# A decoder's first-attention output projection: quantisation, turn, projection and norm sums of four of eight token tiles placed inside the scan stage

### Which function is being tuned?

```python
# x: (4, 256, 256), ctx: (4, 256, 128)
x = x + L0_attn(layernorm(x))          # 16 heads of 16, causal; every projection is a BitLinear
x = x + L0_xattn(ctx, layernorm(x))    # selective scan over ctx, 16 states, gated by layernorm(x)
x = x + L0_ffn(layernorm(x))           # ternary weights, quantised relu^2
x = x + L1_attn(layernorm(x)); x = x + L1_xattn(layernorm(x), ctx); x = x + L1_moe(layernorm(x))

def bitlinear(x, w):                   # per tensor ternary weights, per token 8 bit activations
    sw = 1.0 / clip(mean(abs(w)), 1e-05, None)
    wq = clip(round(w * sw), -1.0, 1.0) / sw
    sx = 127.0 / clip(max(abs(x), axis=-1, keepdims=True), 1e-05, None)
    xq = clip(round(x * sx), -128.0, 127.0) / sx
    return einsum('bse,oe->bso', xq, wq)

# in L0_xattn, with z = layernorm(x) turned to channels first:
state = state * dA + (d * u) * b       # over 256 steps
y = einsum('bdn,bn->bd', state, c)
y = (y + D * u) * silu(z)
```

### What does the change do?

For the first four tiles (batches 0 and 1) the scales are taken in slot 19, rounded on ScalarE in slots 20 and 21, made integers in slot 22, turned by TensorE at the end of slot 23 into the bank of the attention's output, copied by ScalarE into a buffer of their own (XQTF), and projected in slots 29 and 31 into one bank; X += projection is in slot 29 and right after the loop, and there the first half's sums for its norm. Tiles 4 and 5 have their scales in slot 29, tiles 6 and 7 at the end. After the loop the order changes on all engines: the attention output of pair group 14 stands behind the first half's statistics; the first half's gates are made ahead of the contexts; the projections of the second half are added after the first half's second sums; the first half's second norm, its turn and its low part stand ahead of the second half's gates. Banks of the projections and contexts change, and eight filling matmuls ahead of the feed-forward stage are dropped.

```diff
-EARLY, LAST = range(6), range(6, 8)
+FIRST, THIRD, LAST = range(4), range(4, 6), range(6, 8)
-WO_BANKS = (0, 1, 4, 5)
+WO_BANKS = (1, 1, 4, 5)
-CONTEXT_BANKS = ((6, 7), (2, 3))
+CONTEXT_BANKS = ((2, 3), (6, 7))
+        XQTF = LATER[:, 4 * CUT:4 * CUT + 512].bitcast(BF16).rearrange("p (k n) -> p k n", k=KD)
 # GpSimd, after the scan
             roots(1, 0, 4)
             squares(0)
-            roots(2, 4, 4)
+            roots(2, 0, 4)
             squares(1)
             squares(2)
-            squares(3)
-            roots(3, 0, 4)
-            for u in range(4, 7):
+            roots(3, 4, 4)
+            for u in range(3, 7):
                 squares(u)
             roots(4, 4, 4)
             squares(7)
 # ScalarE, in the slots
-                    if s == 29:
-                        att_rounds(EARLY[3:])
+                if m in (20, 21):
+                    act.wait_ge(ev("scales"), 3)
+                    att_rounds(FIRST[:2] if m == 20 else FIRST[2:])
+                if m == 23:
+                    act.wait_ge(ev("xq_t"), 4)
+                    act.activation(XQTF.rearrange("p k n -> p (k n)"), bank[O_BANK][:].bitcast(BF16), ACT.Copy
+                                   ).then_inc(ev("xqt"), 1)
                 if m == 29:
-                    act.wait_ge(ev("scales"), 3)
-                    att_rounds(EARLY[:3])
+                    act.wait_ge(ev("scales"), 4)
+                    att_rounds(THIRD)
 # ScalarE, after the scan
-            act.wait_ge(ev("o_mm"), NPAIR // 2)
             for k in range(KD):
-                act.wait_ge(ev("xq_t"), 3 + k)
-                act.activation(XQT[:, k, 0:6 * P], bank[DECAY_BANKS[k]][:].bitcast(BF16)[:, 0:6 * P], ACT.Copy
+                act.wait_ge(ev("xq_t"), 5 + k)
+                act.activation(XQT[:, k, 4 * P:6 * P], bank[DECAY_BANKS[k]][:].bitcast(BF16)[:, 4 * P:6 * P], ACT.Copy
                                ).then_inc(ev("xqt"), 1)
-            act.wait_ge(ev("xq_t"), 5)
-            act.activation(XQT[:, 0, 6 * P:], bank[2][:].bitcast(BF16)[:, 6 * P:], ACT.Copy).then_inc(ev("xqt"), 1)
-            context(0)
-            context(1)
             gates(0)
-            context(2)
-            gates(1)
-            context(3)
+            for u in range(4):
+                context(u)
-            act.wait_ge(ev("gated"), B)
-            for u in range(4, 7):
+            high(2, 0)
+            context(4)
+            gates(1)
+            for u in range(5, 8):
                 context(u)
-            high(2, 0)
-            context(7)
 # VectorE
+            def attention_scales(tiles):
+                ts = slice(tiles[0], tiles[-1] + 1)
+                dve.wait_ge(ev("on0"), 2 * (tiles[-1] + 1))
+                levels(ATT, tiles).then_inc(ev("scales"), 1)
+                own(dve.tensor_scalar(co[:, ts], si[:, ts], swi[:, 3:4], None, ALU.mult))
+            def project_out(i):
+                dve.wait_ge(ev("wo_mm"), i + 1)
+                for j in range(2):
+                    t = 2 * i + j
+                    ins = dve.scalar_tensor_tensor(X[:, t, :], bank[WO_BANKS[i]][:, j * D:(j + 1) * D],
+                                                   co[:, t:t + 1], X[:, t, :], ALU.mult, ALU.add)
+                return ins
+            def first_norm(n, tiles):
+                ts = slice(tiles[0], tiles[-1] + 1)
+                dve.wait_ge(ev("root"), n)
+                dve.scalar_tensor_tensor(nt[:, ts], mv[:, ts, 0], -1.0, ny[:, ts], ALU.mult, ALU.mult
+                                         ).then_inc(ev("ln1"), 1)
                 read_out(m)
-                if m == 31:
-                    attention_out(14)
                 if m == 29:
-                    dve.wait_ge(ev("on0"), 12)
-                    levels(ATT, EARLY).then_inc(ev("scales"), 1)
+                    attention_scales(THIRD)
+                    project_out(0)
                 for n in MAXIMA_AT[m]:
                     maxima(n)
+                if m == 19:
+                    attention_scales(FIRST)
+                if m == 22:
+                    dve.wait_ge(ev("rounded"), 4 + len(FIRST))
+                    integers(ATT, FIRST, 1)
 ...
-            dve.wait_ge(ev("rounded"), 4 + len(EARLY))
-            integers(ATT, EARLY, 1)
+            own(project_out(1))
+            pool_root(sums(halves[0]), 0, 4)
+            attention_out(14)
+            dve.wait_ge(ev("rounded"), 4 + len(FIRST) + len(THIRD))
+            integers(ATT, THIRD, 1)
+            first_norm(1, halves[0])
             attention_out(NPAIR // 2 - 1)
             dve.wait_ge(ev("on0"), NPAIR // 2)
             quantise(ATT, LAST, 1)
-            # (the projection sums, statistics and norm products of both halves stood here)
+            own(dve.tensor_scalar(co[:, 6:], si[:, 6:], swi[:, 3:4], None, ALU.mult))
+            for k in range(KD):
+                xqt_out(8, k, DECAY_BANKS[k], slice(6 * P, TOK))
 ...
             gate(range(B // 2))
             add_gated(range(B // 2))
             pool_root(sums(halves[0]), 0, 4)
+            project_out(2)
+            own(project_out(3))
+            dve.wait_ge(ev("root"), 2)
+            normalise("ln", halves[0])
+            pool_root(sums(halves[1]), 4, 4)
+            first_norm(3, halves[1])
+            low(2, 0)
             gate(range(B // 2, B))
-            dve.wait_ge(ev("root"), 3)
-            normalise("ln", halves[0])
             add_gated(range(B // 2, B))
             pool_root(sums(halves[1]), 4, 4)
             dve.wait_ge(ev("root"), 4)
-            low(2, 0)
             normalise("ln", halves[1])
 # TensorE, in the slots
+                if g == 10:                       # in values(g)
+                    pe.wait_ge(ev("xqt"), 3)
+            def first_half_turned():
+                pe.wait_ge(ev("on0"), 10)
+                for k in range(KD):
+                    for t in FIRST:
+                        if k == 0:
+                            pe.wait_ge(ev("xq"), T + t + 1)
+                        ins = pe.transpose(bank[O_BANK][:].bitcast(BF16)[:, k * 512 + t * P:k * 512 + (t + 1) * P],
+                                           XQ[1][:, t, k * P:(k + 1) * P], identb[:])
+                    ins.then_inc(ev("xq_t"), 1)
+            def project(i):
+                rows = XQTF if i < 2 else XQT
+                for j in range(2):
+                    t = 2 * i + j
+                    for k in range(KD):
+                        ins = mm(bank[WO_BANKS[i]][:, j * D:(j + 1) * D], rows[:, k, t * P:(t + 1) * P], W0T[:, 3, k, :],
+                                 k == 0, k == KD - 1)
+                ins.then_inc(ev("wo_mm"), 1)
 ...
+                if m == 29:
+                    project(0)
+                if m == 31:
+                    pe.wait_ge(ev("cm"), CREDIT + 31)
+                    project(1)
 ...
+                if m == 23:
+                    first_half_turned()
 # TensorE, after the scan
-            transpose_xq(T, EARLY, DECAY_BANKS[0])
+            transpose_xq(T, THIRD, DECAY_BANKS[0])
             pe.wait_ge(ev("exp0"), 2 * NPAIR)
-            keep_clock(4, 2)
-            # (the projections of all eight tiles and contexts 0 to 2 stood here)
+            keep_clock(4, KT_BANK)
+            context(0)
+            pe.wait_ge(ev("xqt"), 5)
+            transpose_xq(T, LAST, DECAY_BANKS[0])
             turned_gates(0)
             turned_gates(1)
-            context(3)
-            turned_gates(2)
-            turned_gates(3)
+            pe.wait_ge(ev("xqt"), 7)
+            pe.wait_ge(ev("on0"), NPAIR // 2)
+            pe.wait_ge(ev("cm"), CREDIT + 32)
+            project(2)
+            project(3)
+            for u in range(1, 4):
+                context(u)
 ...
-            for u in range(4, 7):
+            transpose_xn(2, 0)
+            context(4)
+            turned_gates(2)
+            turned_gates(3)
+            for u in range(5, 8):
                 context(u)
-            transpose_xn(2, 0)
-            context(7)
             pe.wait_ge(ev("ck_out"), 7)
-            keep_clock(8, 6)
```

More of the change, by code:

```diff
@@ L888, in context @@
                 t, q = u // 4, u % 4
+                if u in (4, 6):
+                    act.wait_ge(ev("gated"), u - 2)
                 act.wait_ge(ev("cv_mm"), u + 1)
@@ L1130, in quantise, with xqt_out @@
                 integers(src, tiles, n)
-            def xqt_high(n, b, cols):
+            def xqt_out(n, k, b, cols):
                 dve.wait_ge(ev("xq_t"), n)
-                dve.tensor_copy(XQT[:, 1, cols], bank[b][:].bitcast(BF16)[:, cols]).then_inc(ev("xqt"), 1)
+                dve.tensor_copy(XQT[:, k, cols], bank[b][:].bitcast(BF16)[:, cols]).then_inc(ev("xqt"), 1)
             for name in ("cm", "scan"):
@@ L1158, in _ @@
             dve.tensor_scalar(T2f, T2f, MAGIC + 1, MAGIC - 1, ALU.min, ALU.max).then_inc(ev("w0_bound"), 1)
-            xqt_high(2, 1, slice(0, TOK))
+            xqt_out(2, 1, 1, slice(0, TOK))
             def queries_keys(i):
```

(12 more changed lines are left out.)

### What does the profiler show before the change?

How to read it: one execution, slowest core, us unless ns; L and a number is a source line. 1 busy time by engine, 2 the same in 40 slices (tenths; PEclk the granted TensorE clock), 3 DMA queues, 4 the chain that set the end, 5 groups by cost and what they waited for, 6 DMA issues and landing times.

```text
span 394.0 us, 6133 instructions; the slowest of 8 cores (385.0 to 394.0 us)
## 1 busy us (share of the span) xinstructions
PE 328.3 (83%) x2140; PEld 229.4 (58%) x2140; DVE 280.7 (71%) x591; ACT 236.5 (60%) x434; POOL 196.8 (50%) x183
## 2 busy tenths in 40 slices
PE   5899648597888898888688678887879897999997
PEld 2344235476666675666454336665766686985674
DVE  0789999579999999999957868998652336425231
ACT  2757996267676777667755775994447326632221
POOL 8255699669999999999302672774000000000000
PEclk9899985989999999999999998999989998999999
DMA  8912969964567956644000140005595220000000
GB/s 189 321 49 59 247 191 212 250 200 159 161 194 138 315 136 172 184 140 161 2 0 3 32 181 2 0 2 221 203 323 215 101 115 0 1 2 0 2 0 13
DMA packets 16272, 48.23 MB, mean 122 GB/s; under 512 B 2473, under 2 KB 3538, under 8 KB 14834
## 3 DMA queue, kind: packets, MB, share of 16 engines
q1 hardware_dynamic: 16242, 47.84, 40.6%
HBM read 43.40 MB, written 4.44 MB: 121 GB/s over the span
## 4 chain that ended last, share of the span: by engine, by line
PE 43%; DVE 25%; ACT 12%; DMA 7%; issue 5%; SPq 4%; POOL 4%; DVEq 0%; ACTq 0%; POOLq 0%
PE bank L1518 31%; PE decays L1518 6%; DVE DA L1254 4%; DVE XNT L1254 4%; ACT decays L764 4%; DMA QST<-q_parts 3%; DVE bank L1231 3%; DMA CTXP<-ctxT_dram 2%; DVE rm L1372 2%; SPq L390 1%; DMA k_parts<-QK 1%; SPq L394 1%; DVE stats L1087 1%; POOL ny L612 1%; PE decays L1957 1%
## 5 line engine op out<-in xcount | busy, mean ns | idle before, releaser
L580 POOL TENSOR_TENSOR scan_mem<-DTU,QTC 128x1024 f32<-128x1024 f32 x32 | 75.8, 2369 | 4.3 <-DMA QTC<-rows_b 3.5
L612 POOL TENSOR_TENSOR ny<-nv,halves_down 128x4 f32<-128x4 f32 (+1 forms) x8 | 7.2, 904 | 107.1 <-DVE nv L1096 107.0
L1518 PE MATMUL bank<-KST,QST 128*128 128x128 f32 (+1 forms) x128 | 30.6, 330 | 22.3 <-DVE bank L1231 12.7
L764 ACT ACTIVATE decays<-UD,A 128x510 f32<-128x510 f32 x64 | 41.4, 681 | 2.8 <-DVE XNT L1254 2.5
L1254 DVE TENSOR_TENSOR_SCAN DA<-decays,scan_mem 128x1024 f32<-128x1024 f32 x16 | 36.5, 2283 | 2.4 <-ACT decays L764 2.3
L1254 DVE TENSOR_TENSOR_SCAN XNT<-decays,scan_mem 128x1024 f32<-128x1024 f32 x16 | 36.5, 2283 | 1.8 <-issue 1.4
L1518 PEld LDWEIGHTS bank<-KST,QST 128*128 128x128 f32 x128 | 21.4, 210 | 27.3 <-DVE bank L1231 13.3
L1745 PE MATMUL bank<-identf,PROD 128*128 128x128 f32 x256 | 34.3, 278 | 0.0
L1518 PE MATMUL bank<-QST,KST 128*128 128x512 f32 x64 | 27.9, 436 | 2.7 <-ACT PRT L781 1.3
L1745 PEld LDWEIGHTS bank<-identf,PROD 128*128 128x128 f32 x256 | 29.4, 144 | 0.8
L781 ACT ACTIVATE PRT<-bank 128x512 f32<-128x512 f32 x21 | 12.6, 598 | 27.4 <-PE bank L1518 27.4
(11 more groups left out here) (371 smaller groups left out, 878.5 us busy)
## 6 DMA issues: line engine op xcount, KB each, us to landing
QTC<-rows_b SPq DMA_DIRECT2D x16, 512.0 KB, 5.2
LATER<-rows_b SPq DMA_DIRECT2D x15, 352.0 KB, 4.7
KST<-k_parts SPq DMA_DIRECT2D x32, 128.0 KB, 2.6
QST<-q_parts SPq DMA_DIRECT2D x32, 128.0 KB, 2.9
WEA<-we_dram SPq DMA_DIRECT2D x4, 768.0 KB, 10.0
WQ<-wq_dram SPq DMA_DIRECT2D x1, 2048.0 KB, 7.6
UD<-wo_dram SPq DMA_DIRECT2D x1, 2048.0 KB, 8.4
X<-x_dram SPq DMA_DIRECT2D x1, 1024.0 KB, 7.9
```

Of the source, the lines that this page charges most:

```text
L580: pool.tensor_tensor(DBU[:, m % 2].rearrange("p (k n) -> p k n", k=KD), DTU[:, :, cs], BROW[:, m % 4].unsqueeze(1).broadcast_to([P, KD, 51 ...
L612: pool.tensor_tensor(ny[:, t0:t0 + tiles], nv[:, t0:t0 + tiles], halves_down[:, 0:tiles], ALU.pow).then_inc(ev("root"), 1)
L764: ins = act.activation(DAP[:, 2 * k:2 * k + 2, 1:], DT[:, k, half * 512:half * 512 + 512].rearrange("p (b l) -> p b l", b=2)[:, :, 1:], AC ...
L1518: return pe.matmul(o, l, r, start=start, stop=stop)
```

### What were the times without the change?

| what | value |
|---|---|
| time, median of 2 (lowest to highest) | 395.43 us (394.15 to 396.71) |
| the profiled execution's own time | 395.69 us |
| its span on the slowest core (core 1) | 394.0 us |
| spans of the 8 cores | 385.0 to 394.0 us |
| granted TensorE clock, by core | 0.965 to 0.982 of full speed |
| busy share of the span | PE 83%, DVE 71%, ACT 60%, POOL 50% |

### What was expected?

VectorE was taken to pace the scan stage (busy 9.61 of 10 us), added work lengthening it almost one for one. 2.8 + 2.4 + 1.7 - 2.1 - 5.4 - 3.5 = -4.1 us: 395.4 becomes 391.3 us, between 387.0 and 396.5.

### Did it help?

New time over old: 1.0217, so slower.

| | before | changed kernel |
|---|---|---|
| time, median | 395.48 us (10 runs) | 404.01 us (11 runs, 401.88 to 405.18) |
| ratio | | 1.0217, 95% interval 1.019 to 1.0244 |
| spans of the 8 cores, one execution | 385.0 to 394.0 us | 394.7 to 403.4 us |
| median of the core spans | 389.0 us (8 spans) | 398.7 us (96 spans, 12 executions) |
| scan of slot 10 to scan of slot 31, each core | 89.7 us (one core 90.7) | 97.7 to 100.3 us |

The kernel became 8.5 us slower where 4.1 us faster was forecast. The distances in the table are differences of start times in the traces of all cores. They say where the time went: all of it into the scan stage, and the tail behind it, which was to become about 7 us shorter, stayed about as long as it was.

A forecast was written before the change was run, and what follows sets the result against it.

The forecast's parts named there:

- the cost of the scales and integers of four tiles: Scan stage, VectorE: splitting the scales and putting four integer conversions (0.22 us each) inside slot 22 adds about 2.8 us.
- strongest way to the other side: TensorE, in order, stalls in slots 23 to 24, late attention output 5.4 us late; nothing won, ending near 398 us.
- 5.4 for the first half's chain: Tail: first half's projection sums, statistics, root and norm product run while the last pairs finish, saving 5.4 us.
- 3.5 for the low part: Tail: first half's low part no longer stands behind the second half's root, a wait of 3.54 us saved.
- 2.1 for ScalarE's rounding: Rounding leaves the chain: 1.57 us between the last exponentials and 0.5 us in slot 29, about 2.1 saved.
- 2.4 and 1.7 that come back: Tail costs: last values wait for the delayed attention output, about 2.4 us; second half's root wait, about 1.7 us.

### Why was the prediction wrong?

The forecast was a gain of 4.1 us: the scan stage 2.8 us longer, the tail behind it 6.9 us shorter. Measured was a loss of 8.5 us. Below, a slot is the distance from one scan on VectorE to the next, and the last scan is that of slot 31.

- **The main cause: `tensor_scalar` operations of VectorE with their tensors in SBUF waited for GpSimd.** The step that failed is the cost of the scales and integers of four tiles, priced at about 2.8 us net in the scan stage from rows taken where GpSimd was idle (integers: 1.29 us for six tiles behind the loop). The stage became 9.6 us longer (slot 19 to slot 31, 61.6 us against 52.0 in the slowest cores). GpSimd multiplies nearly all the time there (busy 9.79 of 10 us in the kernel before), and two operations on four columns took 0.45 and 2.19 us, each ending 0.03 us behind a GpSimd multiply, and four integer conversions 3.33 us instead of 0.9. With the same work on a PSUM operand they took 0.17, 0.22 and 1.42 us; the median distance from the scan of slot 10 to that of slot 31, which had grown from 89.7 to 99.1 us, fell to 93.8, and the median core span from 398.7 to 393.5 us. Eight four-column operations added to the kernel before cost 9.6 to 13.4 us read from SBUF, and 0.3 us (in two cores 1.0 and 1.3) read from PSUM.
- The Trainium skill has this rule in "SBUF — State Buffer", section "Who interferes with whom": `tensor_scalar` between SBUF tensors can take the ports that VectorE shares with GpSimd, whoever comes first keeps them for its whole instruction, and `tensor_reduce` does not contend. The trace agrees: the held operations ended with the multiplies, and the reduction of 1024 columns took 1.21 us beside running multiplies in all eight cores, as long as the first row maximum over 1024 columns, which had GpSimd idle beside it.
- **A second part of the same term: TensorE.** Twice it starved while it waited for the late maxima: it did 0.08 us of work in 4.5 us and 0.62 in 3.9 us, and then ran at a granted clock of 0.50 (1.2 GHz) for 4.6 and 5 us; slot 21 took 4.96 us instead of 3.71 and slot 24 6.19 instead of 5.00. With the PSUM operands slot 24 took 5.00 to 5.17. The forecast named such a stall as its strongest way to the other side, near 398 us, but put it down to the order of integers, turn and copy on TensorE; it was a consequence of VectorE's delay.
- What remains with PSUM operands is about 4.1 us: 2.1 in slot 19 (the work proper; 1.9 of the forecast 2.8), about 1.0 in slot 22, and up to 1.3 in slot 21. That slot was long where TensorE's clock had fallen: 4.70 to 4.97 us in the four cores at 0.50 to 0.52 in its first 3 us, 3.71 in the two at 1.00, after a stall of about 2.25 us in all of them. What decides between the two is open.
- **The tail was to become 6.9 us shorter: 5.4 for the first half's chain, 3.5 for the low part (the remainder of the turned rows that VectorE computes for the feed-forward matmuls) and 2.1 for ScalarE's rounding, less 2.4 and 1.7 that come back. It gained nothing: from the last scan to the first row maximum of the feed-forward stage it took 45.3 us in six of eight cores and 43.6 and 44.8 in two, against 45.1 to 45.8.** The step that failed: the first half's work was taken off a serial sum, while the end of the tail is set by the second half, the last root and the contexts. The first half's second norm did start 9.2 us earlier (22.0 us behind the last scan instead of 31.2). But the second half's first norm, which lets its gates start, was done 27.7 us behind the last scan instead of 24.8, and contexts 5 to 7 stand behind those gates. The second half's variance was ready at 35.1 us instead of 36.0, and its root began at 39.4 instead of 38.5, behind the squares of contexts 5 and 6 in GpSimd's queue.
- **The 3.5 us for the low part were no gain at all.** The low part left the queue behind the last root, but the second normalisation, the key norms (inverse roots of the sums of squares that the contexts bring) and the first row maximum stayed behind it; VectorE's wait there grew from 3.54 to 5.32 us. The normalisation itself, also a `tensor_scalar` from SBUF to SBUF, took 2.07 us beside GpSimd's squares where it had taken 1.51; no run isolates that.
- That the late contexts hold the root is shown: with their last four cut to 64 of 512 columns the wait fell to 1.92 us and the first row maximum came 42.1 us behind the last scan in five of eight cores (45.3 in six of eight in the changed kernel), with nothing given back (149.6 to 151.3 us from it to the end, 149.2 to 151.7 in the changed kernel). About 1.7 us of their lateness is TensorE's clock: context 5 ran at 0.54 behind a wait for the gates, and in the one core where it ran at 1.00 the root began at 37.7 us instead of 39.4. With the root put ahead of the squares and the key norms behind the first row maximum, that maximum came 41.2 to 41.5 us behind the last scan, but the stage behind it took 154.5 to 156.1 us instead of 149.2 to 151.7: the first and second row maximum stood 7.2 us apart instead of 3.75, with the key norms between them, and TensorE starved for 4.66 us.
- **The 2.1 us for ScalarE's rounding did not arrive.** The last exponential ended 7.6 us behind the last scan in both kernels: the projection of slot 31 stands on TensorE where the rounding stood on ScalarE. The last values then waited for the attention output placed behind the statistics: they began 8.8 us behind the last scan instead of 8.0, a cost of 0.8 us where 2.4 were forecast.

### What carries over to other kernels?

Before an operation is moved onto an engine that shares a stage with a busy GpSimd, look at where its operands lie, not only at its duration elsewhere: in a stage whose VectorE instructions all read or write PSUM, an SBUF-to-SBUF `tensor_scalar` costs what is left of GpSimd's instruction, here up to 2.35 us for four columns, and a spare PSUM column as one operand takes that away. When a half of the work is made early, follow the other half to the end of the stage, through the in-order queue of each engine: a gain arrives only if the last item in it moves.

### What did the runs show of the hardware that was not expected?

- In the scan stage, where GpSimd multiplies nearly all the time, a `tensor_scalar` of 128x4 from SBUF to SBUF took 0.23 to 2.22 us (64 of them, medians of 1.0 to 1.7 us by core), the same from PSUM 0.22 us, 64 times of 64. A reciprocal of 128x4 from SBUF to SBUF took 0.18 us in all eight cores, in four of them beside a running multiply: it was not held.
- GpSimd's own instructions were hardly lengthened in turn: 2.42 us for the multiply that ran beside the integers, 2.35 to 2.40 for the others of that core.
- The integer conversions with a PSUM operand were slower by themselves (1.42 us for four, 0.36 each, against 0.22 each for the six behind the loop of the kernel before, where nothing held them) and cheaper in place. The Trainium skill, "VectorE: DVE Perf Modes", section "Why PSUM operands drop a tier", says that an operand in PSUM keeps an instruction out of the faster mode that needs both SBUF ports. The durations agree with that, but the instruction changed too, from `tensor_scalar` to `scalar_tensor_tensor`, and no run here parts the two.
- After a stall of TensorE of about 2.25 us at the same place, the granted clock stayed at 1.00 in two cores of one execution (the kernel with the PSUM operands) and was 0.50 to 0.52 in four.
